# Allocating whole-row tensors first in an attention, graph-convolution and LSTM kernel

## What was changed

Before, each tensor whose size leaves an odd number of 32-byte units in 64 bytes is followed by a pad of 32 bytes, so that the next one starts on a multiple of 64 bytes. After, the pads are gone, the two such tensors in the middle of the list (`wext`, `a12`) are allocated behind all tensors whose rows are whole multiples of 512 bytes, and one gap after the last small tensor fills up to a multiple of 512 bytes. No instruction, shape or wait is edited.

Worked out from the sizes, with the start of the list at 128 bytes past a multiple of 512: `xs`, the LSTM weights, `work`, `s_hi`, `s_lo`, `v_norm` and the adjacency tensors stay at offset 128. `wa2` and `wt` move from offset 192 to 128, the tensors from `wg_raw` to `ident_r` from 256 to 128, and `hT`, `score`, `prob`, `pT`, `wh`, `h_hi`, `h_lo` and `result1` from 256 to 128. `a12` starts 32 bytes past a multiple of 64, and so do `ebias` and `rinv`, which hold 16 and 4 words per partition.

```diff
-        LINE = 16
+        UNIT, ROW = 8, 128
+        small_units = [0]
 
         def sb(name, shape, dt=fp32):
-
-            tensor = ctx.enter_context(nc.sbuf_tensor(name, shape, dt))
-            words = math.prod(shape[1:])
-            if 0 < words % LINE <= LINE // 2:
-                ctx.enter_context(nc.sbuf_tensor(f"{name}_pad", [P, LINE // 2], fp32))
-            return tensor
+            small_units[0] += -(-math.prod(shape[1:]) // UNIT)
+            return ctx.enter_context(nc.sbuf_tensor(name, shape, dt))
+
+        def fill_row():
+
+            gap = -small_units[0] * UNIT % ROW
+            if gap:
+                ctx.enter_context(nc.sbuf_tensor("row_gap", [P, gap], fp32))
...
-        wext = sb("wext", [P, D + 2])
         wa2 = sb("wa2", [P, P])
         wt = sb("wt", [P, D])
-        a12 = sb("a12", [P, 2])
...
         ident_r = sb("ident_r", [P, P], fp32r)
+        wext = sb("wext", [P, D + 2])
+        a12 = sb("a12", [P, 2])
...
         warm = sb("warm", [P, 1])
+        fill_row()
```

## The computation

```
h = relu(layernorm(x))
x = x + softmax(mask(leaky(s1[i] + s2[j]), adj)) @ (h @ W)       # graph attention
h = relu(layernorm(x))
h = relu(adj @ (h @ Wg0 + bg0)); h = relu(adj @ (h @ Wg1 + bg1)) # two graph convolutions
for p in 1, 2, 3, 4:                    # 256 // p windows of p nodes each
    h[:, last node of each window] = lstm_last(window, Wih[p-1], Whh[p-1], biases)
x = x + h
```

## The kernel as it stood

| | before |
|---|---|
| median of three runs | 444.08 us (443.96 to 446.4) |
| profiled execution | 444.39 us, span 442.6 us |
| TensorE matmul busy | 420.8 us (95%) |
| VectorE busy | 376.4 us (85%) |
| ScalarE busy | 300.6 us (68%) |
| GpSimd busy | 111.6 us (25%) |
| DMA, mean | 27 GB/s |

### Profiler output for the unedited kernel

The page is one execution under the profiler, slowest core; times in us unless marked ns, Lnnn a source line. Parts: engine busy times, 40 slices in busy tenths (PEclk is TensorE's granted clock), DMA queues, the critical chain, the costliest instruction groups (busy, mean ns, idle before and its releaser), DMA issues.

```text
span 442.6 us, 7775 instructions
## 1 busy us (share of the span) xinstructions
PE 420.8 (95%) x2488; PEld 368.7 (83%) x2488; DVE 376.4 (85%) x994; ACT 300.6 (68%) x571; POOL 111.6 (25%) x209
## 2 busy tenths in 40 slices
PE   7679999979999999999999999999999999999995
PEld 6457888869899989898788888999999988887874
DVE  5899999997788889898778878878878788888895
ACT  3779999954576666667767766766767755575552
POOL 3678441413779676640000000000000000000000
PEclk9999999999999999999999999999999999999998
DMA  8920000000000000000000000000000000012116
GB/s 242 331 77 1 1 3 0 0 0 1 2 0 1 1 0 0 0 0 2 1 0 1 0 1 0 0 3 1 0 1 0 2 0 1 0 32 65 48 47 191
DMA packets 14213, 11.74 MB, mean 27 GB/s; under 512 B 995, under 2 KB 12390, under 8 KB 13926
## 3 DMA queue, kind: packets, MB, share of 16 engines
q1 hardware_dynamic: 12118, 10.18, 7.6%
q10 hardware_dynamic: 2064, 1.18, 1.0%
HBM read 7.16 MB, written 4.19 MB: 26 GB/s over the span
## 4 chain that ended last, share of the span: by engine, by line
PE 62%; DVE 24%; issue 6%; ACT 4%; DVEq 1%; DMA 1%; ACTq 0%
PE ps L1070 37%; PE ps L1203 12%; PE ps L1207 6%; DVE score L777 5%; DVE score L743 4%; DVE xs L791 3%; DVE stats L692 2%; PE ps L1132 2%; DVE stats L733 2%; ACT work L604 1%; DVE work L813 1%; PE ps L1050 1%; DVE h_lo L840 1%; ACT work L652 1%; PE ps L1150 1%
## 5 line engine op out<-in xcount | busy, mean ns | idle before, releaser
L652 ACT ACTIVATE work<-ps,bl 128x512 f32<-128x512 f32 (+2 forms) x204 | 111.2, 628 | 28.5 <-PE ps L1207 21.3
L1070 PE MATMUL ps<-h_hi,wl_hi 128*128 128x512 f32 (+3 forms) x252 | 94.6, 375 | 2.2 <-DVE h_lo L840 1.3
L1070 PE MATMUL ps<-h_lo,wl_hi 128*128 128x512 f32 (+3 forms) x252 | 93.7, 372 | 0.0
L1070 PE MATMUL ps<-h_hi,wl_lo 128*128 128x512 f32 (+3 forms) x252 | 93.4, 371 | 0.0
L642 ACT ACTIVATE work<-work 128x512 f32<-128x512 f32 (+2 forms) x56 | 31.6, 572 | 45.3 <-DVE work L937 34.5
L1070 PEld LDWEIGHTS ps<-h_hi,wl_hi 128*128 128x128 f32 x252 | 47.5, 189 | 10.8 <-issue 2.3
L1070 PEld LDWEIGHTS ps<-h_lo,wl_hi 128*128 128x128 f32 x252 | 47.5, 188 | 7.2
L505 POOL TENSOR_SCALAR v_norm<-xs,scale,shift 128x128 f32<-128x128 f32 x64 | 42.9, 684 | 41.6 <-DVE s_lo L862 35.1
L1070 PEld LDWEIGHTS ps<-h_hi,wl_lo 128*128 128x128 f32 x252 | 47.5, 189 | 6.4
L1203 PE MATMUL ps<-s_hi,wl_hi 128*128 128x512 f32 (+2 forms) x144 | 51.9, 362 | 0.0
L1203 PE MATMUL ps<-s_hi,wl_lo 128*128 128x512 f32 (+2 forms) x144 | 51.2, 358 | 0.0
(11 more groups left out here) (139 smaller groups left out, 923.5 us busy)
## 6 DMA issues: line engine op xcount, KB each, us to landing
result<-xs SPq DMA_DIRECT2D x12, 256.0 KB, 2.3
work<-in_w_ih_t SPq DMA_DIRECT2D x1, 1024.0 KB, 9.7
work<-in_w_hh_t SPq DMA_DIRECT2D x1, 1024.0 KB, 8.6
xs<-in_x SPq DMA_DIRECT2D x2, 256.0 KB, 3.8
xs<-in_x SPq DMA_DIRECT2D x1, 512.0 KB, 6.6
result<-xs SPq DMA_DIRECT2D x4, 128.0 KB, 2.5
result<-xs ACTq DMA_DIRECT2D x4, 128.0 KB, 2.8
adj_raw<-in_adj ACTq DMA_DIRECT2D x1, 256.0 KB, 6.6
```

What stands on the lines that cost most here:

```text
L652: nc.scalar.activation(lw[:, par, g, 0:cols], ps[:, 4 * par + g, 0:cols], ACT.Tanh if g == G else ACT.Sigmoid, bias=bl[:, (p - 1) * GATES ...
L1070: ins = nc.tensor.matmul(dst, a, b, start=start and n_ == 0, stop=stop and n_ == 2)
```

## Expected

TensorE's back-to-back matmuls were taken to set the time from about 95 us, VectorE's score work before that. Gains of 0.2 and 0.1 us gave 444.08 - 0.3, about 443.8 us, range 441.2 to 445.3 us.

## On the chip

About level: a run takes 0.39% less time than it did.

| | before | after |
|---|---|---|
| median of 17 runs | 444.05 us (443.6 to 446.4) | 443.01 us (441.83 to 444.31) |
| ratio, after to before | | 0.9961, 95% interval 0.9948 to 0.9974 |
| span of the profiled execution | 442.6 us | 441.2 us |
| TensorE matmul busy | 420.8 us | 420.5 us |
| VectorE busy | 376.4 us | 376.2 us |

The kernel became faster by 0.39%. The 17 runs of each kernel spread over 2.5 to 2.8 us, so the ratio, which weighs all runs, says more than the two medians: 0.39% of 444.05 us is 1.7 us, with 1.2 to 2.3 us as the interval. The shortest runs differ by about as much, 443.60 us before and 441.83 us after.

A forecast was written before the change was run, and what follows sets the result against it.

The forecast's parts named there:

- The node state's matmuls: TensorE's 3 x 137 matmuls of 512 columns: winning 4 ns on each would gain 1.6 us; small chance, counted 0.2 us.
- the 4 ns: TensorE trace before the change: 233 ns per matmul on node state windows at 256, 229 ns on `s_hi` at 128.
- The discount: Counting 0.2 us of 1.6 us, as windows cut in four pieces meant the 4 ns need not be the offset's.
- VectorE as a witness for no difference: Same VectorE subtraction: at most 693 ns writing `h_lo`, 696 ns writing `s_lo`; said to speak for neither offset.
- Phase A: Two VectorE score steps using the moved `score` and `wh`, together 50.7 us: half a per cent is 0.25 us, counted 0.1.
- The small tensors off their 64-byte alignment: `ebias` and `rinv`, read a few words at a time by instructions of about half a microsecond: nothing counted.
- The remark that all large offsets are multiples of 64 bytes: Both old offsets, and the new ones of everything large, were said to be multiples of 64 bytes; no size given.
- The other side: engines that collide at equal offsets: Engines running together collide more: 1% on streamed matmuls, 420.8 us busy, brings 448 us; slower by over 1% had 0.04.

## Afterwards

### Why the prediction was right, and where it was wrong

The main cause, stated outright: the change moved the node state of the LSTM rounds from 256 to 128 bytes past a multiple of 512, the offset at which the LSTM weights already lay, and with both at the same offset each matmul of 512 columns that reads that state in four pieces of 128 starts 5 ns sooner after the one before it. From the start times in the traces, 347 such matmuls took 81.45 us before and 79.65 us after, 1.8 us less, on a stretch where TensorE sets the time. The kernel took 0.9961 of before (0.9948 to 0.9974), 1.7 us less. With the node state alone moved it took 0.9947 (0.9927 to 0.9966); with everything but the node state moved, 0.9993 (0.9973 to 1.0013).

Smaller terms, also from start times: the matmuls of 512 contiguous columns in the one-node rounds went from 232 to 230 ns, 0.3 us over 144 of them, and 198 matmuls of 336 columns in eight pieces went the other way, from 163.0 to 164.1 ns, 0.2 us.

- **The time, 443.8 us within 441.2 to 445.3 and 90% for within 1%.** The median came out at 443.01 us and the ratio within 1%, so both held. The direction was right too, but the size was not: 0.3 us was forecast, and 1.7 us came. The range held because it was wide enough for the whole gain that the forecast had marked down, and not because the 0.3 us was right.
- **The node state's matmuls, 4 ns each on 411 of them, 1.6 us in full, given a small chance and counted as 0.2 us.** This is the step that failed. The bound was close, and so was the 4 ns, which came to 5: thirty matmuls went from 6.99 to 6.80 us, and the three groups of 137 lost 1.9 us of busy time. The discount was wrong. It rested first on the four pieces in which the windows are read, as another explanation of the 4 ns. In a kernel that runs only chains of 24 such matmuls, four pieces took 227 to 229 ns where the offsets suited and 233 ns where they didn't, just like contiguous columns, so the four pieces have no cost of their own. And it asked only where the state lay, never where the weights lay that are read with it.
- **VectorE as a witness for no difference.** That a subtraction takes at most 693 ns at the one offset and 696 ns at the other was read correctly, and it didn't change (693 and 695 ns after). But it was also used to doubt the 4 ns on TensorE, and of those it says nothing: there the question is how two operands of one engine lie to each other.
- **Phase A, 0.1 us.** The two score steps went from 26.4 and 24.3 us of busy time to 26.3 and 24.2 us. The kernel with those tensors moved and the node state at its old place came out at 0.9993, within its uncertainty of no change, as forecast.
- **The small tensors off their 64-byte alignment, nothing counted.** That same kernel, at 0.9993, holds them too, and shows nothing. The remark that all large offsets are multiples of 64 bytes, old and new, decided nothing: among multiples of 64 the chains took from 226.7 to 233.5 ns.
- **The other side: engines that collide at equal offsets, 448 us.** It didn't come. TensorE's two operands do better at equal offsets, and VectorE and ScalarE beside it changed nothing: chains with weights and moving operand at 128 took 226.8 and 227.1 ns with both of them working, 226.7 ns without.

That it is the relation of the two offsets, and not the node state's own, was shown by moving the weights. With the weights at 256 and the node state left at 256, thirty matmuls on the state took 6.81 us and the kernel 0.9978 of before (0.9962 to 0.9995), although the matmuls on the recurrent state, left at 128, became slower (eight of them from 1.83 to 1.86 us). With the weights at 256 and node state and recurrent state at 128, the thirty took 7.00 us and the kernel 1.0029 (1.001 to 1.0047). In the chains, too, the same offset of the moving operand was fast with one offset of the weights and slow with another: at 256 it took 233.1 ns with weights at 128 and 228.8 ns with weights at 256.

What inside the chip makes it so is not settled. In the trace the weights of the next matmul load while the current one streams: before the change, weight loads of 0.19 us (PEld) start every 0.23 us at the same times as the matmuls (PE):

```profile
256.36 0.40 PE L1070 MATMUL ps<-h_hi,wl_hi 128*128 128x512 f32 x1
256.59 0.39 PE L1070 MATMUL ps<-h_hi,wl_lo 128*128 128x512 f32 x1
...
256.36 0.19 PEld L1070 LDWEIGHTS ps<-h_hi,wl_lo 128*128 128x128 f32 x1
256.59 0.19 PEld L1070 LDWEIGHTS ps<-h_lo,wl_hi 128*128 128x128 f32 x1
```

That these two reads of SBUF hinder each other fits everything measured on the LSTM weights, but is inferred. The Trainium skill, "TensorE: Matmul & The Clock Gate", section "Step-by-step: what each phase is for", describes "two independent read ports", one for the streaming operand and one for the weights. If independent means that neither read ever holds up the other, the kernel would have stayed at 1.000 of before under every one of these moves. The measurements differ, 227 against 233 ns by nothing but where the operands start, and with VectorE and ScalarE idle, and they decide.

One small group does not follow. In the second convolution stage the graph weights moved from 256 to 128 too, with the streamed state at 128 all along; the two operands of the bias matmul, `rs_parts` and `b0_parts`, moved together from 256 to 128. Before, then after (16 of each):

```profile
L1070 PE MATMUL ps<-s_hi,wg_lo 128*128 128x512 f32 x16 | 6.3, 392 | 0.0
L1070 PE MATMUL ps<-s_lo,wg_hi 128*128 128x512 f32 x16 | 6.2, 390 | 0.0
L1127 PE MATMUL ps<-rs_parts,b_parts 128*128 128x512 f32 x16 | 6.3, 393 | 0.0
```

```profile
L1074 PE MATMUL ps<-s_hi,wg_lo 128*128 128x512 f32 x16 | 6.2, 390 | 0.0
L1074 PE MATMUL ps<-s_lo,wg_hi 128*128 128x512 f32 x16 | 6.4, 397 | 0.0
L1131 PE MATMUL ps<-rs_parts,b_parts 128*128 128x512 f32 x16 | 6.4, 397 | 0.0
```

The first became a little faster, as its now equal offsets would have it, but the other two became slower, from start to start 228.5 to 233.2 ns and 231.1 to 235.9 ns, 0.15 us together. With the node state alone moved they took 390 and 393 ns as before, and with everything but the node state moved 397 ns both, so the node state is not what slowed them. Why is open, and the rule of equal offsets is shown for the LSTM's matmuls and the chains only. In both of these all weights lie at one offset, so it is also open whether a matmul's own weights count or those of the next one, which load meanwhile.

### What to carry to other kernels

Where streamed matmuls with fresh weights each time set the pace, look at where weights and moving operand start within 256 bytes, and try the same place there. Here it was worth about 5 ns in 232 of a 512-column matmul, 2%, and nothing or 1 ns the other way for matmuls of 336 columns in pieces of 42; one gap ahead of one tensor got all of it. Two small groups of a convolution became slower by the same change, so look at each group again after the move. When a trace shows two like groups of instructions a few nanoseconds apart, take the difference as a price to be won until something else is shown to pay it, and try it alone.

### What was not expected of the hardware

- A matmul's pace depends on the byte offsets of its two operands relative to each other: with weights at 128, the moving operand at 128 took 226.7 ns, at 256 233.1 ns, at 192 228.7 ns and at 64 233.5 ns per 512 columns. Of the offsets tried, those 256 bytes apart always fell into the same group.
- With weights at 128, moving operands that start 32 bytes past a multiple of 64 took 234.0, 233.1 and 233.3 ns (at 32, 96 and 160), about as much as those at 0, 64 and 256. None of the three was fast, and 160 lies between two faster places, 128 and 192 (226.7 and 228.7 ns). Whether such a start has a cost of its own isn't settled by this.
- A 336-column matmul in eight pieces took 163 ns at all six starts, where a contiguous one on `s_hi` took 154 ns in the LSTM rounds (eight in 1.23 us). With 336 columns the higher price goes with the pieces, which four pieces of 128 didn't show with 512.
